# First-stage weight rounded in halves of its columns, with three row tiles started on the first half

## The diff under test

The weight is loaded, scaled and rounded in 32 pieces of 128 x 1024: the first column half of all 16 chunks, then the second. ScalarE takes the sign of all pieces; the two chunks made by VectorE are gone. TensorE runs row tiles 0, 1 and 2 over the first column half as its pieces come, then the same three over the second half, and goes on with tile 3. VectorE evacuates the three first halves in the middle of its scaling, and the preparation of tile 4 stands ahead of the other evacuations. The sum of squares is written to zn's buffer in place of a buffer of its own, which becomes a fourth buffer for the transposed tiles. The order of the transposes of zn, and of the preparation of tiles 4 to 6, changes with it. The last stage keeps its own `ramp`.

```diff
+def ffn_seq(f, j, h):
+
+
+    return j + 3 * h if f == 0 and j < 3 else 2 * j + h
+
...
-
-    n = 2 * j + h
-    return n if f == 0 and n < 4 else (n - 4) % 3 if f == 0 else n % 4
+    n = ffn_seq(f, j, h)
+    if f == 1 or n < 6:
+        return n % 4
+    return (2, 0, 1)[(n - 6) % 3]
...
+def ffn_done(f, j):
+
+    return 32 * f + ffn_seq(f, j, 1) + 1
...
-    M.wf = [at("wf%d" % c, D, F32, 4 + 8 * c) for c in range(KD)]
-    wq1 = [at("wq%d" % c, D, BF16, 4 * c) for c in range(KD)]
+    M.wf = at("wf", KD * D, F32, 2)
+    M.wqh = [[at("wq%d_%d" % (h, c), 1024, BF16, 32 * h + 2 * c) for c in range(KD)] for h in range(2)]
...
-    M.junk = at("junk", D, BF16, 192)
...
-    xqT1 = [at("xqT%d" % i, D, BF16, kb) for i, kb in enumerate((172, 176, 188))]
+    xqT1 = [at("xqT%d" % i, D, BF16, kb) for i, kb in enumerate((172, 176, 188, 192))]
...
+def wf_half(M, h, c):
+    o = (h * KD + c) * 1024
+    return M.wf[:, o:o + 1024]
+
+
+def wf_both(M, c):
+    return M.wf[:].rearrange("p (h c w) -> p h c w", h=2, w=1024)[:, :, c, :]
...
     sp.dma_start(out=M.vecs[:, 0:NVEC], in_=M.vec).then_inc(S.vec_in, 16)
-    for c in range(KD):
-        wait_wq(sp, S, c)
-        sp.dma_start(out=M.s_wq[rows(c), :], in_=M.wq[0][c][:]).then_inc(S.wq_st, 16)
-    turn_xq(0, 3)
+    for k in range(2 * KD):
+        h, c = divmod(k, KD)
+        sp.wait_ge(S.wqd, k + 1)
+        sp.dma_start(out=M.s_wq[rows(c), half(h)], in_=M.wqh[h][c][:]).then_inc(S.wq_st, 16)
+        if k == 27:
+            turn_xq(0, 3)
...
     for c in range(KD):
-        po.dma_start(out=M.wf[c][:], in_=M.WfT[rows(c), :]).then_inc(S.wf_in[c], 16)
+        for h in range(2):
+            po.dma_start(out=wf_half(M, h, c),
+                         in_=M.WfT[rows(c), half(h)]).then_inc(S.wf_in[c + h * (c == 15)], 16)
...
-    wait_wq(po, S, KD - 1)
+    po.wait_ge(S.wqd, 2 * KD)
...
+    def first_tiles(h, tiles, chunks):
+
+        for c in chunks:
+            pe.wait_ge(S.wqd, KD * h + c + 1)
+            for j in tiles:
+                ffn_mm(0, j, h, c, 0)
+                mm = ffn_mm(0, j, h, c, 1)
+                if c == KD - 1:
+                    mm.then_inc(S.mm_pair, 1)
...
-    ramp(0)
-    for j in range(2, NTL):
+    pe.wait_ge(S.tx_cp, 3)
+    first_tiles(0, range(3), range(KD))
+    for j in range(3):
+        if j > 0:
+            pe.wait_ge(S.ev_pair, j)
+        first_tiles(1, (j,), range(2))
+    first_tiles(1, range(3), range(2, KD))
+    for j in range(3, NTL):
         ffn_half(0, j, 0)
         if j == 3:
-            flip_zn(1)
+            flip_zn(0)
+        if j == 4:
+            flip_zn(2)
         ffn_half(0, j, 1)
-        flip_zn(j - 1 if j > 2 else 0)
+        flip_zn(1 if j == 3 else j - 1)
...
-        then(a.activation(out=M.junk[:], in_=M.x[0][j % NX][:], func=AF.Square, bias=l2(j, NEGM),
+        if j == 0:
+            a.wait_ge(S.wsa, 8)
+        else:
+            a.wait_ge(S.tz_pe, 2 * j)
+        then(a.activation(out=M.zn[:], in_=M.x[0][j % NX][:], func=AF.Square, bias=l2(j, NEGM),
...
-        if j >= 1:
-            a.wait_ge(S.tz_pe, 2 * j)
...
-    for c in range(KD):
-        if c not in MADE:
-            a.wait_ge(S.wv, c + 1)
-            if c >= 1:
-                wait_wq(a, S, (c - 1) // 2)
-            a.activation(out=M.wq[0][c][:], in_=M.wf[c][:], func=AF.Sign,
-                         bias=misc(M, NC32)).then_inc(S.wqd, 1)
-        if c == 4:
+    sum_abs(13)
+    sum_abs(15)
+    for k in range(2 * KD):
+        h, c = divmod(k, KD)
+        if k == 10:
             rstd(3)
             center(0, 3)
-        if c == 10:
+        if k == 23:
             scale(0, 3)
+        if k == 30:
+            rstd(4)
+            center(0, 4)
+        a.wait_ge(S.wv, k + 1)
+        if h == 1:
+            a.wait_ge(S.wqd, KD)
+        elif c >= 1:
+            a.wait_ge(S.wqd, (c - 1) // 2 + 1)
+        a.activation(out=M.wqh[h][c][:], in_=wf_half(M, h, c), func=AF.Sign,
+                     bias=misc(M, NC32)).then_inc(S.wqd, 1)
+    scale(0, 4)
     squares(0)
     normalise(0)
+    zn_out(0)
     squares(1)
-    rstd(4)
-    center(0, 4)
-    scale(0, 4)
-    zn_out(0)
     normalise(1)
-    for j in range(3, NTL):
+    rstd(5)
+    center(0, 5)
+    zn_out(1)
+    squares(2)
+    scale(0, 5)
+    normalise(2)
+    zn_out(2)
+    for j in range(4, NTL):
         squares(j - 1)
         if j + 2 < NTL:
             rstd(j + 2)
             center(0, j + 2)
-        if j == 3:
-            zn_out(1)
         normalise(j - 1)
         if j + 2 < NTL:
             scale(0, j + 2)
...
     def mean(j):
-        v.wait_ge(S.ev_pair, 2 * j + 2)
-        if j >= 2:
-            v.wait_ge(S.zn_done, j - 1)
+        v.wait_ge(S.ev_pair, ffn_done(0, j))
+        if j >= 4:
+            v.wait_ge(S.zn_done, j - 3)
...
-    for c in range(KD):
-        v.tensor_scalar(M.wf[c][:], M.wf[c][:], misc(M, RA), C32, ALU.mult, ALU.add).then_inc(S.wv, 1)
-        if c in MADE:
-            v.wait_ge(S.wv, c + 1)
-            then(v.tensor_scalar(M.wf[c][:], M.wf[c][:], C32 - 1.0, C32 + 1.0, ALU.max, ALU.min))
-            wait_wq(v, S, (c - 1) // 2)
-            v.tensor_scalar(M.wq[0][c][:], M.wf[c][:], -C32, None, ALU.add).then_inc(S.wqm, 1)
-        if c == 4:
+    for k in range(2 * KD):
+        w = wf_half(M, k // KD, k % KD)
+        v.tensor_scalar(w, w, misc(M, RA), C32, ALU.mult, ALU.add).then_inc(S.wv, 1)
+        if k == 6:
             moments(0, 3)
-        if c == 9:
+        if k == 21:
             largest(0, 3)
+            v.wait_ge(S.al_ok, 1)
+            for j in range(3):
+                evacuate(0, j, 0)
     quantise(0, 3)
-    v.wait_ge(S.al_ok, 1)
-    for j in range(2):
-        evacuate(0, j, 0)
-        evacuate(0, j, 1)
-        mean(j)
-    for j in range(2, NTL):
-        if j > 2:
-            evacuate(0, j - 1, 1)
-            mean(j - 1)
-            if j + 1 < NTL:
-                quantise(0, j + 1)
+    moments(0, 4)
+    largest(0, 4)
+    evacuate(0, 0, 1)
+    mean(0)
+    evacuate(0, 1, 1)
+    mean(1)
+    quantise(0, 4)
+    evacuate(0, 2, 1)
+    mean(2)
+    evacuate(0, 3, 0)
+    moments(0, 5)
+    evacuate(0, 3, 1)
+    mean(3)
+    largest(0, 5)
+    moments(0, 6)
+    quantise(0, 5)
+    evacuate(0, 4, 0)
+    largest(0, 6)
+    for j in range(5, NTL):
+        evacuate(0, j - 1, 1)
+        mean(j - 1)
+        if j + 1 < NTL:
+            quantise(0, j + 1)
         if j + 2 < NTL:
             moments(0, j + 2)
         evacuate(0, j, 0)
```

More of the change, by code:

```diff
@@ L12 @@
 X_AX = mybir.AxisListType.X
+XY_AX = mybir.AxisListType.XY
 T = 2048
@@ L20 @@
 NX = 5
-MADE = (6, 11)
 C32 = float(np.float32(1.5 * 2.0 ** 23))
@@ L132, in allocate @@
     xqT2 = [at("xqqT%d" % i, D, BF16, kb) for i, kb in enumerate((60, 142, 120))]
-    M.wq, M.x, M.y, M.xq, M.xqT = (wq1, wq2), (x1, x2), (y1, y2), (xq1, xq2), (xqT1, xqT2)
+    M.wr, M.x, M.y, M.xq, M.xqT = wq2, (x1, x2), (y1, y2), (xq1, xq2), (xqT1, xqT2)
     M.vecs = at("vecs", 260, F32, 204)
@@ L138, in allocate @@
     M.bst = [at("bst%d" % i, 24, F32, 205.875 + 0.125 * i) for i in range(2)]
[L139 to L142, removed]
+    M.sm = [at("sm%d" % i, 16, F32, 206.125 + 0.0625 * i) for i in range(6)]
+    M.l2 = [at("l2%d" % i, 8, F32, 206.5 + 0.03125 * i) for i in range(4)]
+    M.wsum = at("wsum", 32, F32, 206.625)
+    M.misc = at("misc", 16, F32, 206.75)
     M.pp = [E_(nc.psum_tensor("pp%d" % i, [128, 1024], F32)) for i in range(4)]
@@ L163, in allocate @@
     S.act_step = sem("act_step")
-    S.wf_in = sems("wf_in", KD)
+    S.wf_in = sems("wf_in", KD + 1)
     S.wtot = sem("wtot")
@@ L169, in allocate @@
     S.wqd = sem("wqd")
-    S.wqm = sem("wqm")
     S.wsa = sem("wsa")
@@ L218, in mv @@
 def mv(M, g, c):
-    return M.sm[g % 4][:, c:c + 1]
+    return M.sm[g % 6][:, c:c + 1]
 MEAN, VAR, LNV, RSTD, MX, B127, INV, NS, SC = range(9)
@@ L249, in turned @@
     return 16 * (13 * f + j + 1 - 3 * (1 - f))
-def wait_wq(eng, S, c):
-    if c in MADE:
-        eng.wait_ge(S.wqm, MADE.index(c) + 1)
-    else:
-        eng.wait_ge(S.wqd, c + 1 - sum(d < c for d in MADE))
+def wf_half(M, h, c):
[3 more added lines that the diff above has]
+    return M.wf[:].rearrange("p (h c w) -> p h c w", h=2, w=1024)[:, :, c, :]
 def load_x(eng, M, S, f, j):
@@ L272, in store_x @@
     dst = M.s_x1 if f == 0 else M.OUT
-    eng.wait_ge(S.ev_pair, 32 * f + 2 * j + 2)
+    eng.wait_ge(S.ev_pair, ffn_done(f, j))
     eng.dma_start(out=dst[rows(j), :], in_=M.x[f][j % NX][:]).then_inc(S.x_st[f][j % NX], 16)
@@ L279, in turn_xq @@
         sp.wait_ge(S.xq_done, 16 * f + j + 1)
-        if j >= 3:
-            sp.wait_ge(S.mm_pair, 32 * f + 2 * (j - 3) + 2)
-        out = M.xqT[f][j % 3][:].rearrange("p (c t) -> p c t", t=128)
+        k = len(M.xqT[f])
+        if j >= k:
+            sp.wait_ge(S.mm_pair, ffn_done(f, j - k))
+        out = M.xqT[f][j % k][:].rearrange("p (c t) -> p c t", t=128)
```

(106 more changed lines are left out.)

## The computation

```python
def ffn(x, weight):                       # x: 2048 x 2048 for each core, weight: 2048 x 2048
    alpha = max(mean(abs(weight)), 1e-8)
    w_q = clip(round(weight / alpha), -1, 1)
    beta = max(max(abs(x), axis=-1) / 127, 1e-8)
    x_q = clip(round(x / beta), -127, 127)
    return (x_q @ w_q.T) * alpha * beta

x = x + 0.5 * ffn(layernorm(x), weight)                       # first stage
x = x + rglru_block(layernorm(x), Wl, Wr, conv, Wa, Wi, Wo)   # hidden width 2560
x = x + 0.5 * ffn(layernorm(x), weight)                       # last stage, the same weight
```

## Where the time went without the edit

| | |
|---|---|
| median of 3 runs | 2094.55 us (2091.43 to 2438.51) |
| profiled execution, its own time | 2097.32 us |
| its span, slowest core (core 2) | 2095.8 us |
| spans of all cores | 2085.0 to 2095.8 us |
| PE busy | 1993.8 us (95%) |
| DVE busy | 805.4 us (38%) |
| ACT busy | 759.2 us (36%) |
| mean granted TensorE clock by core | 0.993 to 0.996 |

### Its profile

The page is one execution under the profiler, slowest core; times in us unless marked ns, Lnnn a source line. Parts: engine busy times, 40 slices in busy tenths (PEclk is TensorE's granted clock), DMA queues, the critical chain, the costliest instruction groups (busy, mean ns, idle before and its releaser), DMA issues.

```text
span 2095.8 us, 23399 instructions; the slowest of 8 cores (2085.0 to 2095.8 us)
## 1 busy us (share of the span) xinstructions
PE 1993.8 (95%) x9394; PEld 910.5 (43%) x9394; DVE 805.4 (38%) x857; ACT 759.2 (36%) x672; POOL 114.3 (5%) x191
## 2 busy tenths in 40 slices
PE   1599999999999999999999999999999799998999
PEld 0244444444444444444444444444444344443444
DVE  7766643554440000043333333333331121525664
ACT  4677763333321111244444444444440000202331
POOL 2011100000000000000000000000000100000100
PEclk9999999999999999999999999999999899999999
DMA  9786552443348653113131313131318966557663
GB/s 312 270 197 187 171 141 61 81 78 69 69 87 166 126 108 79 56 36 71 36 71 36 71 36 71 36 71 39 68 34 180 242 182 202 150 146 170 201 192 110
DMA packets 114139, 246.46 MB, mean 118 GB/s; under 512 B 66288, under 2 KB 66416, under 8 KB 99056
## 3 DMA queue, kind: packets, MB, share of 16 engines
q0 software_dynamic: 26640, 165.69, 33.5%
q1 hardware_dynamic: 87392, 79.29, 13.7%
HBM read 218.21 MB, written 85.98 MB: 145 GB/s over the span
## 4 chain that ended last, share of the span: by engine, by line
PE 88%; DMA 8%; DVE 2%; issue 1%; POOL 0%; ACT 0%; another core or an unknown queue 0%; SPq 0%; DVEq 0%; ACTq 0%; POOLq 0%
PE pp L543 33%; PE pp L525 26%; PE pp L435 18%; PE pp L553 11%; DMA wf<-WfT 2%; DMA s_x<-xs 2%; DMA xqqT<-xqq 1%; DMA xqT<-xq 1%; DMA s_x<-x 1%; DVE wf L887 1%; DMA wo<-WO 1%; DMA xs<-s_x 1%; PE pp L490 1%; DMA x<-xN 0%; POOL wf L365 0%
## 5 line engine op out<-in xcount | busy, mean ns | idle before, releaser
L543 PE MATMUL pp<-u,wgt 128*128 128x512 bf16 x3200 | 690.8, 379 | 0.0
L525 PE MATMUL pp<-znT,wp 128*128 128x512 bf16 x2560 | 552.9, 379 | 0.0
L543 PEld LDWEIGHTS pp<-u,wgt 128*128 128x128 bf16 x3200 | 313.0, 98 | 377.6
L525 PEld LDWEIGHTS pp<-znT,wp 128*128 128x128 bf16 x2560 | 250.4, 98 | 301.6
L435 PE MATMUL pp<-wq,xqT 128*128 128x512 bf16 x1024 | 229.6, 385 | 13.0 <-ACT wq L676 7.1
L435 PE MATMUL pp<-wr,xqqT 128*128 128x512 bf16 x1024 | 223.6, 381 | 10.2 <-DMA xqqT<-xqq 9.9
L933 DVE TENSOR_SCALAR ge<-ge 128x1024 f32<-128x1024 f32 x40 | 27.8, 695 | 404.8 <-ACT ge L743 404.8
L435 PEld LDWEIGHTS pp<-wq,xqT 128*128 128x128 bf16 x1024 | 100.4, 99 | 135.9 <-issue 23.5
L435 PEld LDWEIGHTS pp<-wr,xqqT 128*128 128x128 bf16 x1024 | 100.6, 98 | 133.1 <-issue 13.9
L553 PE MATMUL pp<-wo,gatA 128*128 128x512 bf16 x640 | 141.1, 384 | 12.1 <-DMA wo<-WO 12.1
L935 DVE SCALAR_TENSOR_TENSOR ti<-ti,u 128x1024 f32<-128x1024 f32 x40 | 49.0, 1225 | 268.1 <-ACT ti L748 268.1
(11 more groups left out here) (92 smaller groups left out, 1251.4 us busy)
## 6 DMA issues: line engine op xcount, KB each, us to landing
wgt<-WG POOLq DMA_DIRECT2D x20, 1280.0 KB, 9.1
wp<-WP POOLq DMA_DIRECT2D x40, 512.0 KB, 5.9
x<-xN POOLq DMA_DIRECT2D x16, 1024.0 KB, 5.7
wf<-WfT POOLq DMA_DIRECT2D x16, 1024.0 KB, 34.1
s_x<-x POOLq DMA_DIRECT2D x16, 1024.0 KB, 5.4
s_x<-vbo POOLq DMA_DIRECT2D x16, 1024.0 KB, 9.6
xs<-s_x SPq DMA_DIRECT2D x64, 256.0 KB, 4.3
s_x<-xs SPq DMA_DIRECT2D x64, 256.0 KB, 3.8
```

Of the source, the lines that this page charges most:

```text
L525: mm = pe.matmul(M.pr[n % 4][:, q * 512:(q + 1) * 512], M.wp[b % 4][:, i * 128:(i + 1) * 128], M.znT[:, o:o + 512], start=(i == 0), stop=( ...
L543: mm = pe.matmul(M.pr[m % 4][:, q * 512:(q + 1) * 512], M.wgt[b % 2][:, k:k + 128], M.u[c][:, o:o + 512], start=(c == 0), stop=(c == KH - 1))
```

## On the chip

New time over old: 1.0054, so slower.

The changed kernel takes 2109.96 us (median of 10 runs) against 2095.98 us of the kernel before in the same rounds: a ratio of 1.0054 with an interval of 1.0030 to 1.0078, so it is slower by about half a per cent (0.0054 x 2096 = 11 us; the medians are 14 us apart). The profiled execution has spans of 2097.4 to 2110.1 us, before 2085.0 to 2095.8 us. Medians are of all runs; runs in which one half of the chip was slowed down by a lower clock are left out of every ratio, interval and mean span.

The account below looks back on a forecast made before the run. Bound in turn by the weight load, the rounding and the return of activation slots: tile 5's 12 us gain is given back and about 3 us lost, moving its start from 156.46 to about 160 us; 2097 us, between 2087 and 2105.

Parts of the forecast that it names:

- The sum: First stage: rounding from 69 to about 110 or 111 us, tile 5 at about 160 us, kernel at 2097 us.
- a doubling of the load: Weight load: 45.48 us taking twice as long in half rows, kernel about 2143 us; slower by over 2% had 0.02.
- that TensorE runs without a wait from tile 5 on: TensorE from tile 5 on: no waits, so the kernel's time moves by as much as tile 5's start, 156.46 us before.
- 3 us for tile 5: Start of tile 5: about 160 us instead of 156.46, about 3 us lost after the 12 us are given back.
- the early gain: TensorE's first tiles: three for one pass over the weight instead of two; without further wait tile 5 starts 12 us earlier.
- x5: Load into tile 0's slot: lands at 131 to 138 us instead of 130; ScalarE waits for it ahead of normalising tile 2.
- 41 us of work for the rounding: ScalarE's rounding: 32 halves at 1.06 us, 34 us, plus center, scale and small operations; from 69 to about 110 or 111.
- the end of the rounding before: ScalarE in the kernel before: 14 chunks at 1.99 us, taken to finish at 97.1 us.

## Review

### Why the prediction was wrong

The main cause of the slowdown is the load of the weight. The change loads it in 32 transfers of 1024 columns (4 KB rows) in place of 16 of 2048 (8 KB rows), and the weight lands at 74.0 us in place of 65.4 (medians of the eight cores). All of the rounding waits for the mean absolute value, so it starts 8.5 us later. That edit alone, in the kernel before, gave the same start, 77.1 us, and made the kernel 0.31% slower (interval 0.10 to 0.52%), where the whole change cost 0.54% (0.30 to 0.78%); averaged over cores and runs, its spans grew by 8.3 us, to 2096.1, where those of the changed kernel average 2098.2 us. In the changed kernel, 8 KB rows for seven of the eight pairs of chunks brought the start back to 72.2 us and, beside a run that differed in the load alone, took 5.0 us off the time. Shorter rows and more transfers came together in these runs. That it is the rows is argued from the packets: from 10 to 55 us the DMA engines were busy 0.97 to 1.00 of the time on every core either way, and two 4 KB rows took 8% longer than one of 8 KB.

- **The step that failed.** The sum let the rounding start at 69 us, as before: the load was left out of it. It stood only as the way to a much slower kernel, as a doubling of the load priced at 45 us and given a chance of 0.02. A loss of a fifth of that, from engines that were already busy, was not weighed. With 8.5 us more the sum, 2097 us, comes to 2105.5, just past the end of the range of 2087 to 2105; the median was 2110.
- **A second step failed: that TensorE runs without a wait from tile 5 on,** so that the time moves by as much as tile 5 does. It waits ahead of tile 15, for the tile's transposing transfer, already in the kernel before (3.5 us on its slowest core, 7.5 after). Tile 5 started about 8 us later, the end of the stage came 12.8 us later. That the sum with the later load comes within 5 us of the median is in part luck: it holds 3 us for tile 5 that were not lost, and nothing for tile 15.
- **That the early gain is given back** was right. From the start of the rounding, TensorE has three tiles done after 46.5 us (51.0 before) and the fourth after 61.7 us (72.4 before): a lead of 10.7 us, where 12 were forecast. Tile 5 starts after 90.5 us (90.9 before): the lead is gone, and the forecast loss of 3 us there was a gain of 0.4.
- **The reason given for it was half of it.** The prediction put it on x5, for which ScalarE waits ahead of normalising tile 2. x5 landed at 140.4 us, 63.3 us after the start of the rounding as before (63.8), within the 62 to 69 forecast; TensorE then waited 8.8 us for zn of tile 2 on the slowest core. With the load of x5 left out, tile 5 came only 4.1 us earlier. Two more things hold it. Three tiles that end together also put three normalisations on ScalarE at once, and it ends its signs 44.4 us after the start of the rounding (34.7 before): that is argued from its timeline, no run took its work away. And tile 5 is quantised only after the moments of tile 6, so it waits for x6 too: on three of the eight cores that wait ended last.
- **ScalarE's work was sized right, its waits were left out.** The sum had 41 us of work for the rounding, 34 of them for the 32 halves. Measured were 40.4 and 34.0 us: a half lasts 1.135 us, not 1.06, but the next one starts 1.04 us after it. The rounding took 44.4 us because ScalarE also stood idle for 4.0 us, for the most part waiting for VectorE's scaling; the longest such wait, 2.9 us, comes where VectorE stops scaling to evacuate the three first halves. And the end of the rounding before was read as 97.1 us from a sign in the chain of waits, which was not the last: ScalarE signs to 102.8 us on that core.
- **What stays open.** The 4 us that the first stage loses at its end go with the transposing transfer of tile 15 (it turns the quantised rows for the matmul), which took 20.4 us in place of 16.1, beside the loads of the next weight. Another address for it left it at 20.2 us, and half rows in the kernel before gave 15.1. Over the kernels with the new order of work it was 18.0 to 20.4 us, and with 8 KB rows from 14.9 to 23.2 on single cores. So it is not the address, and half rows alone don't do it. That it depends on what the transfer meets on its way is a guess; the cause was not found. The granted clock adds little there: from the start of tile 15 to the end of the stage it was 16.8 us, before 16.4.

### What to carry to other kernels

When a tensor is split for the sake of a later stage, look at what the split does to the rows of its load: here the DMA engines were already 99% busy, halves of the rows took 8% more of their time, and the work behind the load moved with it. Split the work on a tile without splitting the rows of its transfers, for instance by laying two half chunks side by side in DRAM, which gave back 4.8 of the 8.6 us here. And a gain in the middle of a pipeline lasts only as far as the next buffer that has to come back or the next engine with a queue in order; follow it past there to the end of the stage, because a later wait can undo the gain: here the stage lost 4.9 us behind the point where the forecast stopped.

### What the runs showed of the hardware

- Rows of 4 KB against 8 KB, both filling 128 partitions: 306 to 308 against 333 to 336 GB/s from 10 to 55 us on the core shown, with the DMA engines at 0.99 to 1.00. The Trainium skill's page "Perfetto Trace Analysis", section "DMA Optimizations", advises larger transfers, with 4 KB or 8 KB as its examples. If that is read of rows, for the transfers here have 512 KB and 1 MB, the trace agrees, and shows that between these two there is still 8% of engine time.
- Transfers into 64 partitions: 229 GB/s at a DMA share of 1.02, and an 8 KB packet took 0.584 us in the median where it took 0.309 in transfers to 128 partitions. The Trainium skill's page "SBUF — State Buffer", section "Door 1: The DMA port swizzle", says that partitions 0 to 63 reach 8 of 16 ports, about 218 GB/s; the measured 229 GB/s, with transfers that alternate between the two halves, lies 5% above it.
